# Last tile: order of taking out output blocks and folding the second weights

### What does this kernel compute?

```python
h = _bn(jax.nn.relu(x @ w1.T + b1), g1, be1)      # 1024 wide
h = _bn(jax.nn.relu(h @ w2.T + b2), g2, be2)      # 512 wide
h = h @ w3.T + b3                                 # 256 wide
xc = x
for i in range(N_CROSS):                          # 3
    s = xc @ cross_alphas[i]
    xc = xc * s[:, None] + cross_bias[i] + xc
z = jnp.concatenate([xc, h], axis=1)
z = _bn(z, bn_g, bn_b)
return jax.nn.sigmoid(z @ wf.T + bf)
```

### What was edited?

On ScalarE, block five is taken out ahead of the square root of the first fold, block six right behind it and ahead of all scalings, and block seven behind three scalings; the other scalings follow. On VectorE, the subtractions for slabs 3 and 4 move behind the second fold. No instruction is added or left out.

```diff
             t = TILES - 1
+            relu_h1(t, [5])
             root(2, EARLY)
-            upper_w2(0)
-            relu_h1(t, [5])
-            upper_w2(1)
-            upper_w2(2)
             relu_h1(t, [6])
-            upper_w2(3)
+            for k in range(3):
+                upper_w2(k)
             relu_h1(t, [7])
-            upper_w2(4)
+            for k in range(3, EARLY):
+                upper_w2(k)
             root(3, M1 - EARLY)
             for k in range(EARLY, M1):
                 upper_w2(k)
...
             link(h1_statistics(t, range(EARLY)))
             fold1(2, range(EARLY))
-            lower_w2(range(EARLY))
+            lower_w2(range(3))
             link(h1_statistics(t, range(EARLY, M1)))
             fold1(3, range(EARLY, M1))
-            lower_w2(range(EARLY, M1))
+            lower_w2(range(3, M1))
             hidden_scale(t)
```

### Where does the old version spend its time?

The page is one execution under the profiler, slowest core; times in us unless marked ns, Lnnn a source line. Parts: engine busy times, 40 slices in busy tenths (PEclk is TensorE's granted clock), DMA queues, the critical chain, the costliest instruction groups (busy, mean ns, idle before and its releaser), DMA issues.

```text
span 741.4 us, 20997 instructions
## 1 busy us (share of the span) xinstructions
PE 628.9 (85%) x9088; PEld 561.7 (76%) x9088; DVE 568.9 (77%) x1528; ACT 258.4 (35%) x458; POOL 437.5 (59%) x437
## 2 busy tenths in 40 slices
PE   0059699999989989897989898899969899989967
PEld 0059599999989879897989898899969854454437
DVE  5878367987888696687779785967876869997791
ACT  0085533233333414331432424143313235344320
POOL 5777777777777777777777777777730003232100
PEclk9999799999999999998999999989989999999975
DMA  8953544535354545545353533433350067125240
GB/s 311 405 116 39 103 89 82 128 42 130 40 128 66 104 66 104 117 51 128 42 130 39 130 65 38 65 38 66 40 162 2 30 261 268 66 89 237 70 192 1
DMA packets 25053, 79.33 MB, mean 107 GB/s; under 512 B 9840, under 2 KB 10240, under 8 KB 21120
## 3 DMA queue, kind: packets, MB, share of 16 engines
q0 software_dynamic: 13312, 19.20, 23.9%
q1 hardware_dynamic: 11648, 58.80, 20.4%
HBM read 55.11 MB, written 22.85 MB: 105 GB/s over the span
## 4 chain that ended last, share of the span: by engine, by line
POOL 56%; issue 18%; DVE 12%; PE 10%; ACT 2%; DMA 1%; SPq 0%; DVEq 0%; POOLq 0%; ACTq 0%
POOL nat L378 56%; DVE yb L741 2%; PE tiny L1322 2%; PE acc L1084 2%; PE acc L1085 1%; PE acc L1086 1%; DVE arena L937 1%; DMA nat<-table,index 1%; DVE yb L728 1%; DVE y_stats L747 1%; DVE yb L734 1%; PE tp L1086 1%; PE tp L1084 1%; PE tp L1085 1%; DVE w_raw L937 1%
## 5 line engine op out<-in xcount | busy, mean ns | idle before, releaser
L378 POOL DMA_INDIRECT nat<-table,index x416 | 413.4, 994 | 132.0 <-issue 126.5
L1084 PE MATMUL acc<-xT_sb,arena 128*128 128x128 f16 x2304 | 410.7, 222 | 10.0 <-ACT arena L422 6.4
L1085 PE MATMUL acc<-xT_sb,arena 128*128 128x128 f16 x2304 | 410.3, 222 | 0.0
L1086 PE MATMUL acc<-xT_sb,arena 128*128 128x128 f16 x2304 | 410.0, 222 | 0.0
L1084 PEld LDWEIGHTS acc<-xT_sb,arena 128*128 128x128 f16 x2304 | 231.4, 100 | 12.1 <-ACT arena L422 7.7
L1085 PEld LDWEIGHTS acc<-xT_sb,arena 128*128 128x128 f16 x2304 | 229.6, 100 | 1.7
L1086 PEld LDWEIGHTS acc<-xT_sb,arena 128*128 128x128 f16 x2304 | 229.5, 100 | 0.0
L741 DVE SCALAR_TENSOR_TENSOR yb<-spread,vec_sb,yb 128x256 f32<-128x256 f32 x304 | 122.7, 483 | 0.0
L422 ACT ACTIVATE arena<-acc,vec_sb,iv_h 128x128 f32<-128x128 f32 x128 | 56.5, 453 | 131.8 <-PE acc L1156 131.8
L386 POOL TENSOR_TENSOR arena<-arena 128x512 f16<-128x512 f32 x16 | 23.5, 1470 | 128.9 <-ACT arena L530 128.9
L1112 PE MATMUL tp<-const_sb,nat 128*128 128x128 f32 x293 | 54.1, 315 | 45.2 <-DMA nat<-table,index 29.1
(11 more groups left out here) (272 smaller groups left out, 849.7 us busy)
## 6 DMA issues: line engine op xcount, KB each, us to landing
x_spill<-nat SPq DMA_DIRECT2D x12, 1176.5 KB, 5.6
arena<-w1t SPq DMA_DIRECT2D x4, 2048.0 KB, 18.2
h_spill<-arena SPq DMA_DIRECT2D x16, 512.0 KB, 3.1
nat<-table,index POOLq DMA_INDIRECT x416
arena<-h_spill SPq DMA_DIRECT2D x3, 2048.0 KB, 8.0
w_raw<-x_spill SPq DMA_DIRECT2D x4, 1176.5 KB, 5.2
nat<-x_spill SPq DMA_DIRECT2D x4, 1176.5 KB, 5.3
arena<-x_spill SPq DMA_DIRECT2D x4, 1176.5 KB, 5.4
```

Of the source, the lines that this page charges most:

```text
L378: nc.gpsimd.indirect_dma_start(nat[:, s, f * E:(f + 1) * E], None, table_rows, bass.IndirectOffsetOnAxis(ap=index[:, t, f:f + 1], axis=0), ...
L1084: mm(out, w(0), x(0), start=first, stop=False)
L1085: mm(out, w(0), x(1), start=False, stop=False)
L1086: return mm(out, w(1), x(0), start=False, stop=last)
```

### What were the times without the change?

| what | value |
|---|---|
| time, median of 3 runs | 745.43 us (744.35 to 747.13) |
| the profiled execution's own time | 743.19 us |
| span of the profiled execution | 741.4 us |
| TensorE busy | 628.9 us, 85% |
| VectorE busy | 568.9 us, 77% |
| ScalarE busy | 258.4 us, 35% |
| GpSimd busy | 437.5 us, 59% |
| TensorE's mean granted clock | 0.947 |

### What was expected?

The prediction took the last tile's output blocks to decide the stretch, with block five's late taking out holding up block seven. It took 4.4 us from 745.4, giving 741.0, and predicted 741.1 us, range 739.6 to 743.0.

### Did it help?

Faster: a run takes 0.6% less time than it did.

| what | before | after |
|---|---|---|
| median | 743.78 us (10 runs, 742.76 to 747.13) | 739.51 us (10 runs, 737.25 to 741.76) |
| ratio, with 95% interval | | 0.994 (0.9922 to 0.9959) |
| the profiled execution: its own time, span | 743.19, 741.4 us | 737.25, 735.4 us |
| TensorE's mean granted clock | 0.947 | 0.954 |

The kernel became 4.3 us faster by the medians, 0.6%. The 745.43 us that the prediction started from was the median of the first three runs of before; seven more brought it to 743.78.

What follows compares the result with a forecast made beforehand.

Steps and rivals of the forecast that it cites:

- the wait costs TensorE 3.1 us, and a half clock behind it more: Ahead of last tile's block seven: TensorE busy 0.07 of 3.2 us, then granted clock 0.50 for at least 2.3 us.
- the statistics begin 4.7 us earlier, the two deferred subtractions fit just, and 4.4 us are left at the scale: VectorE, last tile: second statistics at 593.5 against 598.2, subtractions ending near 601.2, sum of squares at 601.4 against 605.87 us.
- from there all is earlier by the same amount: After slab three: TensorE, VectorE's cross blocks and the spill reads all start 4.4 us earlier, through to the end.
- the way to the other side: Deferred subtractions delay last tile's scale, half clock covers second layer's first matmuls; about 746.5 us; slower over 0.5%: chance 0.04.
- 745.4 - 4.4 = 741.0, with a lower end of 739.6: Whole kernel time: level before of 745.4 us less the 4.4 us gain; range 739.6 to 743.0 us.

### Why was the prediction right in its mechanism and missed with its range?

**The main cause.** ScalarE took block five of the last tile out of its bank too late. ScalarE works in program order, and in the kernel before the taking out stood behind the square root and the first scaling, which wait for VectorE's fold; so block five came out 8.9 us after block four instead of 3.1, and TensorE, which needs its bank for block seven, stood still for 3.1 us. With only that one line moved, the time from block four's taking out to the last tile's scale on VectorE fell from 23.51 to 20.49 us, and the kernel took 0.9965 of its time (0.9938 to 0.9993). With the whole change that stretch took 18.68 us, and the kernel 0.994 (0.9922 to 0.9959) of its time. The Trainium skill, page "TensorE: Matmul & The Clock Gate", section "Architectural detail: the array is 16× 32×32, not 1× 128×128", states that ScalarE and VectorE are strict first-in, first-out queues; the trace agrees: block five's taking out began at 591.22 us, right behind a scaling that began at 590.59, though ScalarE had been idle for 5.98 us before the root at 588.80.

**Step: the wait costs TensorE 3.1 us, and a half clock behind it more.** Right. TensorE was busy for 0.07 of 3.2 us, and then ran at a granted clock of 0.50, its lower level of 1.2 GHz, for 2.3 us and more. With the wait filled by 52 matmuls that nothing reads, the wait stayed but the clock held 1.00, block seven came out 1.34 us sooner behind block five, and the stretch to the scale fell from 23.51 to 22.16 us. The half clock's share is thus 1.35 us there (1.58 us against the second profile of before), and it varies: with VectorE's order alone changed, block seven came out 6.52 us after block five, not 5.17, as the clock stayed at 0.50 for 5.6 us. The Trainium skill, page "TensorE: Matmul & The Clock Gate", section "Part 1: The HAM clock gate (the "warmup" mystery)", says that the throttled state is the default and that activity releases it, and that how many matmuls run slow at a kernel's start varies from run to run of one kernel. The traces agree with the first as far as they go: the clock was at 0.50 behind the idle time and back at 1.00 with TensorE at work, by 596.4 us. For the second they show a like scatter in the middle of the kernel: of the same kernel, block seven came out 5.17 us after block five in one profile and 5.41 us in another.

**Step: the statistics begin 4.7 us earlier, the two deferred subtractions fit just, and 4.4 us are left at the scale.** Right in kind, slightly low: counted from block four's taking out, the statistics began 4.8 us earlier and the scale 4.83 us earlier (5.06 us between the second profiles of the two kernels). The subtractions and TensorE's sum of squares came together where the scale began; the prediction had them 0.2 us apart. The five subtractions took 3.40 us where about 3.6 were reckoned, and the scale came 0.4 us sooner after block four than forecast. Block seven was out 0.5 us before its statistics could begin: the chain of work that ended last now stays on VectorE there, with only the root and one scaling of ScalarE in it, and by that chain a still earlier block seven would bring nothing. By single traces ScalarE's order alone gives 3.31 us of the 4.83, and VectorE's on top of it the other 1.52; VectorE's order alone shortened the way from block seven to the scale by 1.59 us.

**Step: from there all is earlier by the same amount.** Right. From the scale to the end it was 135.53 and 135.58 us in two profiles of before, and 135.55 us in one of after. In the other of after it was 137.0, as TensorE had a clock of 0.78 behind a later 2.4 us wait; the second profile of the same kernel had 1.00 there, so it is no fixed price of the change. No run was made to find what decides it.

**Step: the way to the other side.** It did not come. TensorE's clock was 1.00 throughout the stretch in both profiles of the change, and its waits around slab zero and the sum of squares were 0.5 us each.

**The step that failed: 745.4 - 4.4 = 741.0, with a lower end of 739.6.** The difference was right, the level from which it was taken was not: 745.43 us was the median of three runs, and ten runs of the same kernel had 743.78, 1.65 us less. The page of before already had a fourth figure that pointed there: its profiled execution took 743.19 us, less than each of the three. From 743.78 the same subtraction gives 743.8 - 4.4 = 739.4, beside 739.51 measured, which lies 0.09 us under the range. That the medians differ by 4.27 us, so close to 4.4, is in part luck: the ratio's interval allows 3.0 to 5.8 us, and a second comparison gave 743.67 - 737.97 = 5.7 us. The range had been drawn about the gain, and left nothing for the scatter of the level: in eight profiles of these kernels, all the same up to that point, block four of the last tile came out between 579.72 and 584.69 us.

**What stays open.** Whether VectorE's move shows in the whole time. With ScalarE's order alone the kernel took 0.9934 of its time, with both 0.9938 and 0.994, and with VectorE's alone 1.0015 (0.999 to 1.0039), while the traces give the move 1.5 us on top of ScalarE's order and show no later stretch that returns it there. In the profile with VectorE's order alone it was not seen either: the stretch to the scale was only 0.23 us shorter, as the half clock lasted longer, and the rest was 1.7 us longer, with the clock low behind the later wait. Open too is what decides whether the clock falls behind that 2.4 us wait. Nor was it tried what makes the stretch ahead of the last tile scatter by 5 us.

### What carries over to other kernels?

Where two banks alternate, look in the program order of the engine that empties them for anything that waits on a third engine: here one taking out of 0.44 us behind a root and a scaling held TensorE for 3.1 us and cost about 1.4 us more in clock. With that wait gone, look again at what holds the stretch: here it was VectorE, and by the traces moving two of its subtractions took 1.5 us more off. Subtractions that the next consumer doesn't need yet can go behind the longer chain, as far as they end before its next wait does. When a gain of half a per cent is forecast, take the level from more than three runs, or read the stretch itself from profiles: in two profiles each it was 18.68 and 18.68 us after the change and 23.51 and 23.74 us before it, where whole times of one kernel scattered by 4 us and more.

### What did the runs show of the hardware that was not expected?

- The same idle time of TensorE, 2.49 us at the same place, was followed by a granted clock of 1.00 (5.66 us for the work behind it) in one execution of the changed kernel and of 0.78 (7.22 us) in another. Of eight profiles, three had the full clock there; the four that are known to come from one chip all had the lower clock for part of that work, the two from another the full clock throughout, and no run tells the chip from chance.
- Behind the 3.1 us wait for block five, the half clock came in all three profiles that kept that wait unfilled (two of the kernel before, one with VectorE's order alone), and block seven came out 5.17, 5.41 and 6.52 us after block five. 52 matmuls of 128 columns in the wait held the clock at 1.00.
